# A Perceiver block's experts on one Trainium2 core: the second layer with the tokens stationary and the weights streamed in three f32r parts

**Trace summary.** One profiled execution on the slowest core, in us unless ns is written; L12 is line 12 of the kernel. 1 busy time (PEld: TensorE's weight loads), 2 busy tenths in 40 slices (PEclk: granted clock), 3 DMA queues, 4 the chain that ended last, 5 costly groups with the idle time before them and its releaser, 6 DMA issues. The chain is left out here.

```text
span 1954.8 us, 32112 instructions
## 1 busy us (share of the span) xinstructions
PE 1903.1 (97%) x10494; PEld 1595.7 (82%) x10494; DVE 1096.9 (56%) x2447; ACT 977.7 (50%) x2079; POOL 330.1 (17%) x241
## 2 busy tenths in 40 slices
PE   9999999999999989999999999999897999999998
PEld 6787888888888868878888888887765688999997
DVE  3567677677677665676677676676656530000003
ACT  3204676676676573055765775765745441121111
POOL 0300211211211113002112112112552300000001
PEclk9999999999999999999999999999999999999998
DMA  7651111111111146601111111111300907677552
GB/s 245 215 194 44 39 52 41 40 43 40 51 33 38 43 128 199 201 20 52 33 46 48 35 46 46 32 38 43 97 33 23 347 6 268 225 265 263 188 189 67
DMA packets 123281, 198.12 MB, mean 101 GB/s; under 512 B 12741, under 2 KB 62021, under 8 KB 119104
## 3 DMA queue, kind: packets, MB, share of 16 engines
q1 hardware_dynamic: 119040, 188.59, 29.0%
q10 hardware_dynamic: 2880, 4.55, 0.7%
q0 software_dynamic: 1280, 3.93, 0.6%
HBM read 151.50 MB, written 45.81 MB: 101 GB/s over the span
## 5 line engine op out<-in xcount | busy, mean ns | idle before, releaser
L861 DVE TENSOR_TENSOR crs_ptl<-crs_tp,crs_pth 128x512 fp32r<-128x512 f32 x512 | 352.4, 689 | 178.6 <-ACT crs_pth L688 177.9
L688 ACT ACTIVATE crs_pth<-crs_tp 128x512 fp32r<-128x512 f32 x504 | 301.5, 599 | 244.1 <-PE crs_tp L1088 240.8
L606 POOL TENSOR_TENSOR crs_vl<-crs_vraw,crs_vh 128x512 fp32r<-128x512 f32 x128 | 164.9, 1288 | 1070.9 <-ACT crs_vh L695 1070.8
L1079 PE MATMUL crs_ring<-crs_kh,crs_ql 128*128 128x512 f32 x512 | 234.2, 457 | 0.3 <-DVE crs_kl L865 0.3
L1098 PE MATMUL crs_ov<-crs_ptl,crs_vh 128*128 128x512 f32 x512 | 209.5, 409 | 9.2 <-DVE crs_ptl L861 7.0
L1079 PE MATMUL crs_ring<-crs_kh,crs_qh 128*128 128x512 f32 x512 | 202.3, 395 | 0.0
L1098 PE MATMUL crs_ov<-crs_pth,crs_vh 128*128 128x512 f32 x512 | 202.3, 395 | 0.0
L1079 PE MATMUL crs_ring<-crs_kl,crs_qh 128*128 128x512 f32 x512 | 201.4, 393 | 0.0
L1098 PE MATMUL crs_ov<-crs_pth,crs_vl 128*128 128x512 f32 x512 | 199.1, 389 | 0.0
L1088 PEld LDWEIGHTS crs_tp<-all_ident,crs_prob 128*128 128x128 f32 x1024 | 143.0, 140 | 68.7 <-ACT crs_more L677 4.2
L1088 PE MATMUL crs_tp<-all_ident,crs_prob 128*128 128x128 f32 x1024 | 195.2, 272 | 3.4 <-ACT crs_more L677 3.4
(11 more groups left out here) (284 smaller groups left out, 3334.6 us busy)
## 6 DMA issues: line engine op xcount, KB each, us to landing
moe_w<-in_L_ffn_w SPq DMA_DIRECT2D x48, 1024.0 KB, 12.3
v_scratch<-crs_more SPq DMA_DIRECT2D x64, 512.0 KB, 2.9
crs_vraw<-v_scratch SPq DMA_DIRECT2D x128, 256.0 KB, 2.8
ex_w<-in_L_ffn_w SPq DMA_DIRECT2D x16, 1024.0 KB, 13.5
crs_prob<-in_ctx SPq DMA_DIRECT2D x16, 512.0 KB, 4.7
crs_wo<-in_L_xattn_Wo SPq DMA_DIRECT2D x16, 512.0 KB, 4.1
moe_w<-in_L_ffn_sw SPq DMA_DIRECT2D x8, 1024.0 KB, 13.7
qry_wq<-in_L_xattn_Wq SPq DMA_DIRECT2D x16, 256.0 KB, 4.0
```

What stands on the lines that cost most here:

```text
L606: nc.gpsimd.tensor_tensor(vl[:, n % VR, :, :], vraw[:, :, :], vh[:, n % VR, :, :].bitcast(F32), ALU.subtract).then_inc(s["v_lo"], 1)
L688: act.activation(pth[:, k % PT, :], tp[k % PT][:, :], ACT.Copy).then_inc(s["pt_hi"], 1)
L861: v.tensor_tensor(ptl[:, k % PT, :], tp[k % PT][:, :], pth[:, k % PT, :].bitcast(F32), ALU.subtract).then_inc(s["pt_lo"], 1)
L1079: m = pe.matmul(ring[at % RING][:, :], a[:, t // RT, rows], w[:, n % KR, :], start=i == 0, stop=i == 2)
```

**Starting point.**

| | before |
|---|---|
| median of 3 runs | 1955.1 us (1954.94 to 1956.38) |
| profiled execution, span | 1954.8 us |
| TensorE busy | 1903.1 us, 97% |
| VectorE, ScalarE, GpSimd busy | 56%, 50%, 17% |
| granted TensorE clock, mean | 0.993 |
| DMA, mean over the span | 101 GB/s |

**Computes.**

```python
cap = max(1, int(T * CAP_FACTOR / E))          # T = 512, E = 8: 80 slots
logits = xt @ gate_w
top_p, top_i = lax.top_k(softmax(logits), K)   # K = 2
for k in range(K):
    buf = zeros((E, cap, D)).at[e, pos_c].set(xt * keep)
    h = gelu(einsum('ecd,edf->ecf', buf, w1) + b1[:, None, :])      # f = 2048
    y = einsum('ecf,efd->ecd', h, w2) + b2[:, None, :]
    a = einsum('ecr,erd->ecd', gelu(einsum('ecd,edr->ecr', buf, wd)), wu)   # r = 32
    tok = (y + a)[e, minimum(pos_c, cap - 1)]
    out = out + tok * keep * top_p[:, k]
sh = gelu(xt @ sw1 + sb1) @ sw2 + sb2 + gelu(xt @ swd) @ swu
out = out + 0.2 * sh
```

**Patch.** Layer 2 is turned round for 128 of the 160 slots. Their activations are stationary, 128 slots of one chunk at a time, and the weights move, 512 output columns in one matmul; the product is in rows at once, so the transposes fall away. It is made in float32r in three parts, so the weights have to be split: GpSimd casts two chunks at a time to `w2h` (`second_high`), VectorE subtracts to `w2l` (`expert_weight_low`); ScalarE casts the activations to `eh` (`hidden_high`) and VectorE makes `el` (`expert_hidden_low`). The buffers hold two pairs of weights (`WP`) and four of activations (`HP`). The product of pair n is put behind layer 1's pair n + 2 (`LAG`), so that pairs 0 to 5 alternate with layer 1; pair 6 follows pair 5 directly, and pair 7 comes behind the leftover slots.

The other 32 slots keep float32 (`second_rest`): 32 stationary columns, 128 columns of weights moving, the four blocks of output columns each in a strip of 32 partitions of one bank. For the last expert the four strips take different chunks instead, 512 columns each, and the sum over the strips is made by the scatter. The bias becomes a row of `wu`, against a row of ones in `rT`. Output rows are stored in five DMAs instead of one. In the last expert ScalarE splits the weights instead of GpSimd, which gathers then; VectorE's gathered additions stand between its subtractions of pairs 4 to 7. The memsets of `wu` and `rT` move from VectorE to GpSimd.

The diff, cut to what the prediction speaks of:

```diff
@@ gpsimd
+            def second_high(e, i, uses, first=False):
+                pool.wait_ge(w2_ld[i], uses * 64)
+                for n in range(PAIRS):
+                    pool.wait_ge(s["s2_ps"], FC if first and n < WP else e * PAIRS + (FC + n + 1 - WP))
+                    nc.gpsimd.tensor_copy(w2h[:, n % WP, :, :], w2[i][:, 2 * n:2 * n + 2, :]).then_inc(s["s2_hi"], 1)
+
+            for e in range(E - 1):
+                second_high(e, e % 2, e // 2 + 1, first=e == 0)
@@ vector
-            def biased(e):
-                for c in range(KC):
-                    v.wait_ge(s["y_ps"], e * 2 + (c // 2 + 1))
-                    m = v.tensor_scalar(yT[:, c, :], y_ps[c // 2][:, c % 2 * SL:(c % 2 + 1) * SL], b_cols[:, bass.ds(e * KC + c, 1)], None, ALU.add)
...
+            def expert(e, i, last=False):
+                for n in range(WP):
+                    expert_weight_low(e, i, n)
+                for n in range(PAIRS):
+                    expert_hidden_low(e, n)
+                    if n >= WP:
+                        expert_weight_low(e, i, n)
+                    if last and n < 3:
+                        combine(n)
+                    if last and n >= PAIRS // 2:
+                        residual_got(2 * n - PAIRS)
+                        residual_got(2 * n - PAIRS + 1)
...
+            for i in range(TT):
+                for k, banks in enumerate((K0_BANKS, K1_BANKS)):
+                    v.wait_ge(s["c_ps"], i * K + k + 1)
+                    if k:
+                        v.wait_ge(s["c_ok"], i * K + k)
+                    v.scalar_tensor_tensor(X[:, i, :], bank[banks[i]][:, :], topp[:, i, k:k + 1], X[:, i, :], ALU.mult, ALU.add).then_inc(s["c_ok"], 1)
@@ scalar
+            def hidden_high(e, n):
...
+                act.wait_ge(s["h_ok"], e * PAIRS + (n + 1))
+                act.wait_ge(s["s2_ps"], e * PAIRS + (FC + n + 1 - HP))
+                act.activation(eh[:, n % HP, :, :], hT[:, 2 * n:2 * n + 2, 0:M0], ACT.Copy).then_inc(s["sh_hi"], 1)
@@ tensor
-            def turn(e):
-                pe.wait_ge(s["y_ok"], e * 2 + 2)
-                for k in range(K):
-                    for c in range(KC):
-                        m = pe.transpose(t_ps[k][0:CAP, c * P:(c + 1) * P], yT[:, c, k * CAP:(k + 1) * CAP], ident[:, :])
-                    m.then_inc(s["yt_ps"], 1)
...
+            def second(e, i, n, first):
...
+                if n == 0 and not first:
+                    pe.wait_ge(s["y_hi"], e * 2 - 2)
+                pe.wait_ge(s["sh_lo"], e * PAIRS + (FC + n + 1))
+                pe.wait_ge(s["s2_lo"], e * PAIRS + (FC + n + 1))
+                for q in range(2):
+                    for k, (h, w) in enumerate(((el, w2h), (eh, w2l), (eh, w2h))):
+                        m = pe.matmul(y_ps[i][:, :], h[:, n % HP, q, :], w[:, n % WP, q, :], start=n + q + k == 0, stop=False)
+                m.then_inc(s["s2_ps"], 1)
+
+            def second_rest(e, i, last):
...
+                for n in range(FC):
+                    if n == FC - 2:
+                        pe.wait_ge(s["h_ok"], e * PAIRS + PAIRS)
+                    tokens = hT[:, n, M0:SL]
+                    if last:
+                        pe.matmul(rest_ps[strip(n % STRIPS), :], tokens, w2[i][:, n, :], start=n < STRIPS, stop=False)
+                    else:
+                        for j in range(STRIPS):
+                            pe.matmul(rest_ps[strip(j), 0:P], tokens, w2[i][:, n, columns(j)], start=n == 0, stop=False)
+                for j in range(STRIPS):
+                    m = pe.matmul(rest_ps[strip(j), columns(j) if last else slice(0, P)], rT[:, M0:SL], wu[i][:, columns(j)], start=False, stop=True)
+                m.then_inc(s["y_ps"], 1)
...
-                for n in range(4):
...
-                if not first:
-                    turn(e - 1)
-                layer1(4)
...
+                for n in range(PAIRS):
                     layer1(n)
...
+                    if n >= LAG:
+                        second(e, i, n - LAG, not second_use)
...
+                second(e, i, PAIRS - LAG, False)
                 if not last:
                     fetch(e + 1, 1 - i, first)
-                pe.wait_ge(w2_ld[i], uses * 64)
-                pe.wait_ge(s["h_ok"], e * (FC // 2) + FC // 2)
-                for c in range(KC):
...
-                    for n in range(FC):
-                        pe.matmul(o, w2[i][:, n, c * P:(c + 1) * P], hT[:, n, :], start=n == 0, stop=False)
-                    m = pe.matmul(o, wu[i][:, c * P:(c + 1) * P], rT[:, :], start=False, stop=True)
...
+                second_rest(e, i, last)
+                second(e, i, PAIRS - 1, False)
+                pe.matmul(y_ps[i][:, :], rT[:, 0:M0], wu[i][:, :], start=False, stop=True).then_inc(s["y_ps"], 1)
```

More of the change, by code:

```diff
@@ L1585, in experts @@
     STRIDE = 1024
-    SB1 = E * KC
+    CONSTS = 11
+    STORES = 5
     PG = 4
@@ new lines, in _ @@
+            expert(0, 0)
+            expert(1, 1)
+            with v.Fori(1, (E - 2) // 2) as m:
+                expert(m * 2, 0)
+                expert(m * 2 + 1, 1)
+            expert(E - 2, 0)
+            expert(E - 1, 1, last=True)
+            for n, at_ps in ((1, rest_ps), (0, y_ps[1])):
+                v.wait_ge(s["y_hi"], (E - 1) * 2 + (2 - n))
+                v.tensor_tensor(yl[:, n, :], at_ps[:, :], yh[:, n, :].bitcast(F32), ALU.subtract).then_inc(s["y_lo"], 1)
+            v.wait_ge(s["chain"], ch.n + TT * K)
@@ new lines, in expert @@
+            def expert(e, q, first=False, last=False):
+                if last:
+                    act.wait_ge(w2_ld[q], E // 2 * 64)
+                    act.wait_ge(s["s2_lo"], (E - 1) * PAIRS + FC)
+                    for n in range(WP):
+                        second_part_high(e, q, n)
+                for n in range(PAIRS):
+                    hidden(e, n)
+                    hidden_high(e, n)
+                    if last and n >= WP:
+                        second_part_high(e, q, n)
+                    if n == 0 and not first:
+                        outputs(e - 1, 1 - q)
+                    if n == 4:
+                        act.wait_ge(s["r_ps"], e + 1)
+                        act.activation(rT[0:R, :], bank[6][0:R, 0:SL], ACT.Gelu)
@@ L2138, in expert, with strip, columns @@
-            def expert(e, i, uses, first=False, last=False):
+            def strip(j):
+                return slice(j * M1, (j + 1) * M1)
+            def columns(j):
+                return slice(j * P, (j + 1) * P)
+            def second(e, i, n, first):
+                if n == 0 and not first:
+                    pe.wait_ge(s["y_hi"], e * 2 - 2)
[5 more added lines that the diff above has]
+                m.then_inc(s["s2_ps"], 1)
@@ new lines, in scatter @@
+            def scatter():
+                pe.wait_ge(s["y_lo"], 4)
+                for i in range(TT):
+                    for part in (yl, yh):
+                        pe.matmul(bank[K1_BANKS[i]][:, :], comb[:, 2, i * P:(i + 1) * P], part[:, 1, :], start=part is yl, stop=False)
+                pe.wait_ge(s["y_lo"], 5)
+                for i in range(TT):
+                    for k, banks in enumerate((K0_BANKS, K1_BANKS)):
+                        for part in (yl, yh):
+                            m = pe.matmul(bank[banks[i]][:, :], comb[:, k, i * P:(i + 1) * P], part[:, 0, :], start=k == 0 and part is yl, stop=part is yh)
+                        m.then_inc(s["c_ps"], 1)
@@ L2139, in expert @@
+            def expert(e, i, uses, first=False, second_use=True, last=False):
                 pe.wait_ge(w1_ld[i], uses * 64)
```

208 lines of the change are left out of this document (104 added, 104 removed).

**Forecast.** The expert stage was taken as bound by what TensorE streams. Experts 0 to 6 give 28.5 us, last expert and tail 6.8: 35.3 off 1954.8 makes 1919.5, as a median 1920 us; range 1914 to 1930.

**Outcome.** Run time went down by 1.7%.

The changed kernel takes **1925.0 us** (median of four runs, 1921.4 to 1929.3) against 1955.7 us for the kernel before in the same session: a ratio of **0.9833, 95% interval 0.9814 to 0.9853**. The forecast was 1920 us with a range of 1914 to 1930. One execution of the kernel before, in the session of after_again and the repairs, took 6797 us and is left out of that session's ratios.

A forecast was written before the change was run, and what follows sets the result against it.

The forecast's parts named there:

- The stage is bound by TensorE's stream: Expert stage: one unbroken list of matmuls, 39.31 us an expert; the change is worth what it takes out, less new waits.
- The price of an expert: Each expert: 39.3 us less 20.0 removed plus 15.8 added makes 35.1 us, 4.2 us shorter (expert 0: 3.3).
- The products: Second layer, 128 whole rows: 48 float32r matmuls of 512 columns at 0.227 us, 10.9 us an expert.
- alternating with float32 costs nothing: Float32r products between float32 chunks: no extra cost, as first-stage float32r rows keep 2.72 us for twelve.
- The strips: The 32 leftover slots: 136 records in four column strips, taken as 4.0 us an expert (3.7 from below, 14.8 from above).
- the closing product: End of each expert: one float32 matmul of 512 columns, rT times wu, two records of 0.454 us, 0.9 us.
- Both rivals on them: Leftover strips: only two run side by side, 1947 us, chance 0.06; or strips take turns, 2006 us, chance 0.04.
- The feeders at nothing: Weight splits on GpSimd and VectorE: hidden, 2.6 us against 3.54 at the seventh pair; rival 1928 us, chance 0.12.
- Nothing is due: Expert 0's first product: weights split by 1631.8 us, TensorE ready at 1632.3, so no wait (bounds 0 and 2 us).
- about 18 us earlier: Expert 0's second-layer weights: wanted about 18 us earlier than in the kernel before.
- Last expert and tail: Last expert to end of kernel: 54.1 us becomes 47.3 us, 6.8 us less.
- The stall behind the gathered additions: Last expert, seventh pair: VectorE ready at 28.4 us, TensorE wants it at 26.8; 1.6 us stall (bounds 0 and 4).

The follow-up runs named there:

- after_again: The changed kernel itself, unaltered, run again with more runs; 1927.6 us, ratio 0.9853 to the kernel before.
- the repairs: Three small edits of the changed kernel, one upon the other: adds_behind, wd_moved, el_ahead; 1925.6, 1919.1 and 1922.9 us.
- lag_four: The changed kernel with each product of experts 0 to 6 four pairs behind its first-layer chunk, not two; 1941.6 us.
- wd_moved: adds_behind plus wd's eight matmuls put right ahead of the leftover slots instead of between first-layer pairs; 1919.1 us, ratio 0.9811.
- adds_behind: The changed kernel with all eight gathered additions of the last expert behind VectorE's last split, none between the splits; 1925.6 us.
- el_ahead: wd_moved plus, in expert 0 alone, the first pair's hidden part subtracted ahead of the second pair's weights; 1922.9 us, ratio 0.9810.
- low_thrice: The changed kernel with VectorE's subtraction of each weight pair made three times; 1995.4 us.
- one_buffer: The changed kernel with one buffer pair for the split weights in place of two; 1967.6 us.

**Why the prediction was right, and where it missed.**

- **The stage is bound by TensorE's stream.** Right. The chain is TensorE's alone through experts 1 to 6, and each edit that lengthened or delayed its stream showed up in the period.
- **The price of an expert: 35.1 us forecast, 35.29 measured.** The products cost 1.38 + 1.37 + 1.38 + 1.39 + 1.38 + 2.74 + 1.59 = 11.2 us where 10.9 was put: the term left out the step behind the 32-column tiles (1.59 against 1.38) and 0.02 us a group. That alternating with float32 costs nothing was read from a row that does not show it: L2057's twelve records stand between L2049's, which are float32r too. The strips cost 3.85 us where 4.0 was taken, the closing product 0.86 for 0.9.
- **The strips.** Both rivals on them fell: 0.028 us a record stands next to the lower bound of 0.027. The 62 ns that the Trainium skill gives for a matmul in one mode of decoding (TensorE: Matmul & The Clock Gate, section "Wait — 56ns, not 53.3ns?") do not bind here; by it, an estimate, these records would have taken 8.4 us, and they took 3.85.
- **The feeders at nothing.** Right, with the margin nearly as worked out: 3.54 - 2.6 = 0.94 us forecast, 0.80 to 0.98 measured, at the place named. GpSimd and VectorE do meet, for 0.42 us in a pair: the cast takes 1.26 us in place of 1.04. Where the products were bunched (lag_four), their meeting cost some 0.9 us an expert. The rule of the Trainium skill (SBUF — State Buffer, section "SBUF: two separate sides"), that the later of the two stands still until the other's instruction ends, agrees with the rows of lag_four to some 0.15 us: a cast that began with 0.93 us of a subtraction left took 0.78 us more than its 1.04, and a subtraction that began with 0.98 us of that cast left took 0.83 us more than its 0.42.
- **"Nothing is due" in expert 0: this step failed,** by little. The term forecast 3.3 us and 2.9 came; 0.2 of the gap is the price of an expert again (4.2 forecast, 4.0 measured), 0.2 is a wait ahead of the first product. The working took one cast and one subtraction, some 2.5 us, behind the landing. From the first cast to the first product it is 1630.83 - 1626.20 = 4.63 us:

```profile
1626.20 2.03 POOL L1785 CAST ex_w2h<-ex_w 128x1024 fp32r<-128x1024 f32 x2 [61.58 <-DMA ex_w<-in_L_ffn_w]
...
1627.34 3.09 DVE L1918 TENSOR_TENSOR ex_w2l<-ex_w,ex_w2h 128x1024 fp32r<-128x1024 f32 x2 [4.25 <-POOL ex_w2h L1785]
...
1630.83 0.19 PEld L2206 LDWEIGHTS moe_bank<-ex_w2h,ex_el 128*128 128x128 f32 x1 [0.17 <-DVE ex_el L1922]
```

There are two casts in a row, the first subtraction takes 1.96 us beside the second cast, and the hidden part's subtraction stands behind the second weight pair's as well. The first product then takes 1.58 us in the chain, not 1.38. That it was no more is luck: the first cast could begin 3.73 us into the stage, where the landing was put at 4.6, and TensorE's three pairs took 8.43 us, where 7.7 was put, since the granted clock stood at 0.50, its lower level, from 1624 to 1626 us (the 12.78 us of the earlier trace rows hold such a stretch as well, spread over 80 records). In wd_moved, after_again and adds_behind the wait was 0.3 to 0.7 us, and el_ahead shows its cause: with the order turned it is gone. The "about 18 us earlier" is 14 by the rows, 1646.24 (the old start of layer 2) less 1632.3; nothing rests on it.
- **Last expert and tail: 6.8 us forecast, 6.2 measured.** The stall behind the gathered additions was put at 1.6 us. By starts it is 2.2 us in two pieces, 0.8 ahead of the sixth product and 1.4 ahead of the seventh (the list of waits has 0.51 and 1.17): the rows landed 23.2 us into the expert, not 22.2. The price of the products and wd's step back add 0.4 us; the strips (3.79 us for 4.0) and the tail give some back. From the scatter's first matmul the tail is 1919.5 - 1908.5 = 11.0 us where 11.3 was put.
- **What the sum stood on.** The forecast of 1920 us took the 1625 us ahead of the experts as fixed. They vary by some 8 us between executions of one kernel, more than any term of the sum was off. The forecast span of 1919.5 us, met to the digit, is therefore luck in part; that the median came at 1925 is put down to this part and not to the change, since the stage itself repeats to 0.4 us in the two executions that were profiled.

**What to carry to other kernels.**

A feeder that is hidden has two numbers, and both are needed: its work in a period against the period of the engine it feeds (VectorE's 1.65 us against TensorE's 3.55 here; 4.7 when the subtraction is made three times), and its delay at the one place with the least cover (0.8 us to spare at the seventh pair). Leftover columns of a matmul are cheap as column tiles if neighbours in the stream lie in different strips, and dear if they don't: 0.028 against 0.100 us a record, from the order alone. When an edit is worth a per cent or two, measure it on its own stage in the trace, from its first to its last instruction; the time of a whole run carries the clock of all that goes ahead.

**What the runs showed of the hardware that was not expected.**

- Four 32-column strips gave 0.100/0.0284 = 3.5 times the rate of one. The Trainium skill, TensorE: Matmul & The Clock Gate, section "Measured speedup vs the span model", has 2.38 for three such tiles of 512 columns; here it is four of 128 columns, in float32.
- A step back from 32-column tiles to whole ones costs 0.2 us on TensorE: 2.37 against 2.17 us for the chunk behind wd, 1.59 against 1.38 for the product behind the leftovers.
- In experts 1 to 6 the granted clock of TensorE fell below 1.00 only in the two kernels in which it stood still longest (low_thrice: 0.96 over 1723.6 to 1766.0 us; one_buffer: 0.96 over 1708.9 to 1750.5). That expert of one_buffer took 41.7 us, its neighbour, with the same waits at 1.00, 40.34: a stall there could cost more than its own length. That the stalls bring the lower clock is not shown, as the neighbour had them too.
